# Edge counts in eight tiles per turn over all 105 turns, with 32-bit tables for TensorE's registers

## The diff under test

The tables from which TensorE loads its registers become 32-bit numbers. The tiles' slots and due numbers stand in rows of 12 words of 4 bytes instead of 16 of 2 bytes; the table of due groups moves to a free part of another tile, eight words per turn. TensorE masks the loaded numbers with 1023 before it waits on them. The edge tiles per turn go from 10 to 8 (`CB`), so that the count takes all 105 turns instead of 84, and the places in SBUF for key comparisons from 5 to 4 (`CR`).

```diff
--- before.py
+++ after.py
@@ -22,7 +22,6 @@
 F16 = mybir.dt.float16
 I32 = mybir.dt.int32
 I16 = mybir.dt.int16
-U16 = mybir.dt.uint16
 ALU = mybir.AluOpType
 ACT = mybir.ActivationFunctionType
 AX = mybir.AxisListType
@@ -42,7 +41,8 @@
 KS = 14
 ROW_BIT = 15
 DIGIT = 11
-ROW16 = 16
+ROW = 12
+WHOLE = 1023
 
 
 def gnn_program(nc, x, src, dst, edge_type, weights, biases, beta, out):
@@ -108,11 +108,11 @@
     CG = NB // JB
     CW = JB * RB
     assert CG <= 8 - XB and CW <= 512 and SLOTS * D <= 512
-    CB = 10
-    CR = 5
+    CB = 8
+    CR = 4
     CTURNS = -(-NT // CB)
     CQ = CTURNS * CB
-    assert (L - 1) * TURNS < CTURNS < L * TURNS and CB % CR == 0 and CQ + CR < KW
+    assert (L - 1) * TURNS < CTURNS <= L * TURNS and CB % CR == 0 and CQ + CR < KW
     PARTS = [[] for _ in range(BODY)]
     for n in range(CG * CB):
         PARTS[n * BODY // (CG * CB)].append((n // CG, n % CG))
@@ -201,6 +201,7 @@
         pick = part(TC * PW).rearrange("p (c g) -> p c g", c=TC)
         wordt = part(TC * P)
         assert used[0] <= NK * ET
+        banks_due = b7[:, 0:NT]
         keyb = blk[:, 0:ET // 2].bitcast(BF16)
         pos, posi, word = key1[:, 0:ET], blkt[:, 0:ET], key2[:, 0:ET].bitcast(I32)
         most = max(CP, EP)
@@ -230,13 +231,12 @@
 
         ltri = oh[:, 0, :]
         shiftw = oh[:, 1, :]
-        spots = x0st[:, :, :].rearrange("p u w -> p (u w)").bitcast(U16)
-        steps_of = spots[:, 0:NT // PAIRS * ROW16].rearrange("p (k w) -> p k w", w=ROW16)
+        spots = x0st[:, :, :].rearrange("p u w -> p (u w)").bitcast(I32)
+        steps_of = spots[:, 0:NT // PAIRS * ROW].rearrange("p (k w) -> p k w", w=ROW)
         slot_at, tile_due = steps_of[:, :, 0:PAIRS], steps_of[:, :, PAIRS:PAIRS + PAIRS // SLOTS]
-        banks_due = spots[:, NT // PAIRS * ROW16:(NT // PAIRS + CTURNS) * ROW16].rearrange(
-            "p (k w) -> p k w", w=ROW16)[:, :, 0:CB]
-        assert PAIRS + PAIRS // SLOTS <= ROW16 and CB <= ROW16 and CQ == NT and HW % CB == 0
-        assert (NT // PAIRS + CTURNS) * ROW16 <= 2 * (X0 - 2) * G3
+        assert GT <= WHOLE and CG * MB <= WHOLE and WHOLE & WHOLE + 1 == 0
+        assert PAIRS + PAIRS // SLOTS <= ROW and CB <= ROW and CQ == NT and CB % 4 == 0
+        assert NT // PAIRS * ROW <= (X0 - 2) * G3
         spare = oh[:, 2:8, :].rearrange("p u d -> p (u d)")
         x0 = [x0st[:, q, :] for q in range(X0 - 2)] + [spare[:, 0:G3], spare[:, G3:2 * G3]]
         iota_r = iota_w[:, 0:RB]
@@ -328,15 +328,15 @@
             both = nc.values_load_multi_w_load_instructions(
                 steps_of[0:1, k, 0:PAIRS + PAIRS // SLOTS], engines=[mybir.EngineType.PE], min_val=0, max_val=(GR - 1) * D,
                 skip_runtime_bounds_check_because="steps_of holds D times a tile's number modulo GR, and tiles due from 1 "
-                                                  "to GT, made in this program as 16-bit numbers without a sign")[1]
+                                                  "to GT, made in this program")[1]
             return both[0:PAIRS], both[PAIRS:]
 
         def banks_at(k):
 
             return nc.values_load_multi_w_load_instructions(
-                banks_due[0:1, k, :], engines=[mybir.EngineType.PE], min_val=0, max_val=CG * MB,
+                banks_due[0:1, bass.ds(k * CB, CB)], engines=[mybir.EngineType.PE], min_val=0, max_val=CG * MB,
                 skip_runtime_bounds_check_because="banks_due holds CG times a group's number from 1 to MB, made in this "
-                                                  "program as 16-bit numbers without a sign")[1]
+                                                  "program")[1]
 
         def reg_wait(eng, s, value):
 
@@ -489,9 +489,8 @@
                 if k < 2:
                     nc_.tensor_scalar(blkt[:, halves(k)], ps[:, 5 + k, 0:HW], float(D), None, ALU.mult)
                 elif k < 4:
-                    rows = slice((k - 2) * (HW // CB), (k - 1) * (HW // CB))
-                    nc_.tensor_scalar(banks_due[:, rows, :], ps[:, 3 + k, 0:HW].rearrange("p (k q) -> p k q", q=CB),
-                                      float(CG), float(CG), ALU.mult, ALU.add)
+                    nc_.tensor_scalar(banks_due[:, halves(k - 2)], ps[:, 3 + k, 0:HW], float(CG), float(CG),
+                                      ALU.mult, ALU.add)
                 elif k < 6:
                     step(nc_.tensor_tensor(tile[:, halves(k - 4)], iota_s[:, halves(k - 4)],
                                            ps[:, 4 + 3 * (k - 4), 0:HW], ALU.subtract))
@@ -1068,7 +1067,7 @@
                     if cells and u == 0:
                         ready = banks_at(TURNS * l + i)
                     if t == 0:
-                        reg_wait(pe, s_seq, due[u % PAIRS // SLOTS] + GT * l)
+                        reg_wait(pe, s_seq, (due[u % PAIRS // SLOTS] & WHOLE) + GT * l)
                         pe.wait_ge(s_oh, i * (BODY // SLOTS) + (first // SLOTS + n + 1))
                         pe.wait_ge(s_add, i * BODY + (first + u + SLOTS))
                     mm = pe.matmul(ps[0:RB, 6 + n % 2, t * D:(t + 1) * D], oh[:, u % U, 0:RB], grow[:, bass.ds(at[u % PAIRS], D)],
@@ -1079,7 +1078,7 @@
                         k = i * CB + (CB * TURNS * l + q)
                         if c == 0:
                             pe.wait_ge(s_co, k + 1)
-                            reg_wait(pe, s_cz, ready[q])
+                            reg_wait(pe, s_cz, ready[q] & WHOLE)
                         mm = pe.matmul(ps[:, c, 0:CW], cl[:, q % CR, c * P:(c + 1) * P], cr[:, q % CR, :],
                                        start=False, stop=False, skip_group_check=True)
                         if c == CG - 1:
```

## What the kernel has to compute

```python
def gnn(edge_index, edge_type, x, weights, biases):      # L = 3 layers
    dest, src = edge_index
    out = x
    for l in range(3):
        X = jnp.einsum('ne,ref->rnf', out, weights[l])
        msg = X[edge_type, src] + biases[l][edge_type]
        hidden = segment_sum(msg, dest, num_segments=3125)
        out = relu(hidden) if l < 2 else hidden
    return out

def attention(x, beta, edge_index):                      # self loops added again
    row, col = edges + loops
    alpha = beta * sum(x[row] * x[col]) / (norm[row] * norm[col])
    alpha = softmax of alpha over the edges of each row
    return segment_sum(alpha[:, None] * x[col], row)

x = layernorm(x + gnn(...)); x = layernorm(x + attention(x, ...))
```

## Baseline

| what | value |
|---|---|
| time, median of 3 runs | 4087.6 us (4086.78 to 4088.33) |
| the profiled execution | 4089.7 us |
| its span | 4087.9 us |
| mean granted clock of TensorE | 0.832 |
| busy: TensorE, VectorE, ScalarE, GpSimd | 70%, 67%, 20%, 63% |
| GpSimd's gathers | 2418, 946 ns each, 2288.1 us |

### Its profile

One profiled execution on the slowest core, in us unless ns is written; L12 is line 12 of the kernel. 1 busy time (PEld: TensorE's weight loads), 2 busy tenths in 40 slices (PEclk: granted clock), 3 DMA queues, 4 the chain that ended last, 5 costly groups with the idle time before them and its releaser, 6 DMA issues.

```text
span 4087.9 us, 54943 instructions
## 1 busy us (share of the span) xinstructions
PE 2880.1 (70%) x14075; PEld 1870.6 (46%) x14077; DVE 2724.8 (67%) x9147; ACT 820.6 (20%) x1995; POOL 2588.1 (63%) x2738
## 2 busy tenths in 40 slices
PE   7799966766676677766767677777775444446998
PEld 4455544444444444444444444444443333334776
DVE  9998876666666567666666666766664333336999
ACT  2588801001000100100100100000010000003665
POOL 0677757777777772777777777447777777771000
PEclk9899978888888889888888888888886555557999
DMA  4100013433433344343343343343334222223664
GB/s 155 53 2 2 2 43 77 84 76 73 86 79 72 81 83 162 82 80 74 80 81 76 74 84 78 98 151 77 72 84 81 53 53 53 53 53 103 189 191 142
DMA packets 373872, 336.29 MB, mean 82 GB/s; under 512 B 262034, under 2 KB 326090, under 8 KB 373448
## 3 DMA queue, kind: packets, MB, share of 16 engines
q0 software_dynamic: 87104, 158.80, 18.6%
q1 hardware_dynamic: 83112, 113.25, 8.3%
q10 hardware_dynamic: 203360, 60.73, 6.1%
HBM read 225.44 MB, written 107.13 MB: 81 GB/s over the span
## 4 chain that ended last, share of the span: by engine, by line
POOL 44%; PE 25%; issue 17%; DVE 10%; DMA 3%; ACT 0%; SPq 0%; DVEq 0%; POOLq 0%; ACTq 0%
POOL region L952 44%; PE ps L1029 9%; PE ps L1074 4%; PE ps L1083 4%; DMA region<-x_of_type,arrays 3%; PE ps L1144 3%; PE ps L1114 2%; PE ps L1172 2%; DVE region L622 1%; DVE region L394 1%; DVE region L556 1%; DVE region L734 1%; DVE arrays L428 1%; DVE region L557 1%; DVE arrays L439 1%
## 5 line engine op out<-in xcount | busy, mean ns | idle before, releaser
L952 POOL DMA_INDIRECT region<-x_of_type,arrays x2418 | 2288.1, 946 | 902.2 <-issue 720.2
L1074 PE MATMUL ps<-region,oh 128*102 x5040 | 1149.6, 333 | 926.6 <-SPq L854 538.5
L1074 PEld LDWEIGHTS ps<-region,oh 128*102 128x102 f32 x5040 | 953.3, 211 | 1513.9 <-issue 1260.3
L551 DVE TENSOR_SCALAR oh<-iota_w,arrays 128x102 f32<-128x102 f32 x2528 | 727.7, 289 | 1260.2 <-PE ps L1074 1242.3
L1083 PE MATMUL ps<-region 128*128 128x510 f16 x4200 | 1415.6, 426 | 178.7 <-issue 168.2
L622 DVE TENSOR_TENSOR region<-region,ps 102x128 f32 x2520 | 710.9, 282 | 4.1 <-issue 3.7
L1083 PEld LDWEIGHTS ps<-region 128*128 128x128 f16 x4200 | 449.7, 107 | 256.3 <-issue 201.0
L1241 ACT COPY region<-ps 128x510 f32<-128x510 f32 x155 | 89.8, 580 | 2321.9 <-PE ps L1083 2321.4
L556 DVE TENSOR_SCALAR region<-ps,arrays 128x640 f16<-128x640 f16 x844 | 458.9, 544 | 0.0
L935 POOL DMA_INDIRECT scattered_edges<-region x304 | 295.9, 973 | 208.2 <-DVE shiftcol L458 110.5
L557 DVE TENSOR_SCALAR region<-ps,arrays 128x510 f16<-128x510 f16 x844 | 399.1, 473 | 0.0
(11 more groups left out here) (216 smaller groups left out, 1439.2 us busy)
## 6 DMA issues: line engine op xcount, KB each, us to landing
edge_counts<-region ACTq DMA_DIRECT2D x155, 255.0 KB
region<-x_of_type,arrays POOLq DMA_INDIRECT x2418, 2.5
arrays<-edge_counts SPq DMA_DIRECT2D x40, 960.0 KB, 5.2
x_of_type<-region SPq DMA_DIRECT2D x50, 576.0 KB, 2.8
edge_absent<-region ACTq DMA_DIRECT2D x155, 127.5 KB
region<-edge_absent SPq DMA_DIRECT2D x40, 480.0 KB, 4.3
x_of_type<-x0st SPq DMA_DIRECT2D x51, 192.0 KB, 1.8
scattered_edges<-region POOLq DMA_INDIRECT x304
```

The lines of the kernel that those rows point to most:

```text
L551: ins = nc_.tensor_scalar(oh[:, t % U, 0:RB], iota_r, rowf[:, t % NT:t % NT + 1], None, ALU.is_equal)
L952: pool.indirect_dma_start(out=grow[:, t % GR * D:(t % GR + 1) * D], out_offset=None, in_=xt, in_offset=bass.IndirectOffsetOnAxis(ap=gix[:, ...
L1074: mm = pe.matmul(ps[0:RB, 6 + n % 2, t * D:(t + 1) * D], oh[:, u % U, 0:RB], grow[:, bass.ds(at[u % PAIRS], D)], start=True, stop=True)
```

## Expected

GpSimd's gathers were taken to set the pace of the layers. The sum was 4087.6 + 26 (late square root) - 3 (faster stores) - 3 (shorter layer ends) = 4107.6 us, range 4097 to 4115.

## Timing with the edit

The edit cost 0.56% of the run time.

The changed kernel takes 4109.1 us (median, 4104.14 to 4114.53) where the kernel before, timed with it, takes 4086.84 us (4085.44 to 4088.33): 22.3 us or 0.56% slower, ratio 1.0056 with a 95% interval of 1.0045 to 1.0067. The profiled execution spans 4109.5 us, 21.6 us more than before, at a mean granted clock of 0.867 instead of 0.832.

The account below looks back on a forecast made before the run.

Parts of the forecast that it names:

- gathers set the pace of the layers: Through the three layers: GpSimd's gathers set the pace, 75.6 us in every 100, with key comparisons beside them and without.
- register loads and the tables lie in slack: TensorE in the layers: fewer register loads, at most 6 us of issue at a time, fall into slack except behind last gathers.
- The delay of the root: ScalarE after the last layer: square root at 3752 instead of 3726.20, 26 us late, less 3 us for faster stores.
- the mask loads hang on the last store too: After the last layer: SyncE's loads of the absent-edge mask wait for the last store, so nothing behind can hide the delay.
- the ends of layers 0 and 1 would each get 1 to 2 us shorter: Behind the last gather of each of the first two layers: 1 to 2 us gained each, 3 us together.

## Afterwards

### Why the prediction was right

It said 4107.6 us, 4097 to 4115, slower with a chance of 0.93; measured were 4109.1 us.

**The main cause.** Counting eight edge tiles per turn in all 105 turns instead of ten in the first 84 moves the last group's counts from 3101.72 us to 3707.17 us, the end of the last layer. From the first copy of these counts to ScalarE's table load are 39.3 us, which used to run under the gathers and now begin 8 us behind the last of them. Turning the sums and VectorE's work up to the variance still run beside them, to 3727.9 us; the other 18.5 us, and the table load of 1.28 us behind them, delay the square root with nothing to hide them. The square root runs 21.5 us later (3747.72 instead of 3726.20), and the span is 21.6 us longer. Two runs show it from both sides. With only ScalarE's copying of the last group held back to the end of the last layer, and nothing else changed, the kernel before went from 4086.95 to 4105.67 us. With the last group's ten stores made three groups earlier (they then carry another group's counts), the changed kernel went from 4109.1 to 4091.23 us; the kernel before took 4086.84 and 4086.95 us beside these two. So about 18 of the 22.3 us are the stores. Of the 4.3 us left, 2.4 are the longer end of the third layer, where TensorE waits for ScalarE's last five copies, and 1.3 the load of the square root's table, which used to lie 580 us earlier.

**That gathers set the pace of the layers, whatever comparisons run beside them:** right. GpSimd's gathers are busy 75.63 us of every 100 with eight, ten or no edge tiles per turn, and the third layer's take 1006.3 us without comparisons beside them and 1006.2 us with them.

**That register loads and the tables lie in slack:** right as far as it can be measured. With only the new tables and masks the kernel took 4088.35 us, ratio 1.0004 with an interval of 0.9994 to 1.0013, which leaves room for up to 5 us.

**The delay of the root, 26 us less 3 us for quieter queues:** right in mechanism and nearly in size. The last counts were ready at 3707.17, not 3709, and the 42.0 us of copies, mask and stores became 39.3 us, 2.7 us less once no gathers were on the DMA engines. The root came 21.5 us late where 23 were forecast.

The Trainium skill, "TensorE: Matmul & The Clock Gate", in "Architectural detail: the array is 16× 32×32, not 1× 128×128", states that ScalarE's and VectorE's queues are strictly first in, first out, and only TensorE may pull its weight loads forward. The trace agrees: VectorE waited 20.16 us for a square root of 0.25 us whose inputs had been there since 3727.9 us, because stores stood ahead of it in ScalarE's program.

**That the mask loads hang on the last store too:** right. With the last group's stores given to SyncE the kernel took 4100.94 us. The root was in time, at 3728.6 us, but TensorE stood 7.02 us in its first score until the mask had landed.

**That the ends of layers 0 and 1 would each get 1 to 2 us shorter, 3 us together, with eight edge tiles and fewer register loads instead of ten:** wrong, nothing came in sum. From the last gather to the turning of the sums are, before, 11.42 us in layer 0 and 11.34 us in layer 1 (in the last layer, without comparisons, 9.0), and after, 10.85 and 12.05 us. VectorE makes a pair of comparisons per edge tile; the first of each pair is counted in these windows (window and length, VectorE busy and count, clock, DMA share, GB/s), before:

```profile
1544.60:1556.02 11.42, 2.72 (x5) 1.00 0.04 11
2621.17:2632.51 11.34, 2.72 (x5) 1.00 0.04 12
```

and after:

```profile
1545.98:1556.83 10.85, 2.18 (x4) 1.00 0.32 74
2621.38:2633.43 12.05, 2.17 (x4) 0.86 0.09 16
```

One pair of comparisons less stands in each end. In layer 0 the end became 0.57 us shorter, about half of what the pair's two instructions take (0.54 + 0.47 us), and the gathers before it took 0.8 us more (1008.9 from first to last instead of 1008.1). In layer 1 the end became 0.71 us longer, at a granted clock of 0.86 where the kernel before had 1.00. Why the clock was lower there no run shows. The kernel in which SyncE issued the last stores, the same up to there, took 12.24 and 11.74 us for these ends, the first at a clock of 1.00. So the step's gain of 3 us measured 0.1 us the other way: a pair less did not shorten the ends by more than they vary from one execution to the next. VectorE's and TensorE's rows at the end of layer 0, before:

```profile
1552.52 0.59 PE L1083 MATMUL ps<-region 128*128 128x510 f16 x2
...
1554.42 0.54 DVE L556 TENSOR_SCALAR region<-ps,arrays 128x640 f16<-128x640 f16 x1
1554.88 0.47 DVE L557 TENSOR_SCALAR region<-ps,arrays 128x510 f16<-128x510 f16 x1
...
1555.67 0.29 DVE L622 TENSOR_TENSOR region<-region,ps 102x128 f32 x1
1556.01 4.09 PEld L1103 LDWEIGHTS ps<-ident,region 102*128 102x128 f32 x28 [3.39 <-DVE region L622]
```

and after:

```profile
1553.75 0.38 PE L1082 MATMUL ps<-region 128*128 128x510 f16 x1
...
1554.81 0.54 DVE L555 TENSOR_SCALAR region<-ps,arrays 128x640 f16<-128x640 f16 x1
1555.27 0.47 DVE L556 TENSOR_SCALAR region<-ps,arrays 128x510 f16<-128x510 f16 x1
...
1556.49 0.29 DVE L621 TENSOR_TENSOR region<-region,ps 102x128 f32 x1
1556.83 3.35 PEld L1102 LDWEIGHTS ps<-ident,region 102*128 102x128 f32 x20 [3.08 <-DVE region L621]
```

In both kernels TensorE has done its last tile just under 3 us before the turning (2.90 and 2.70 us) and waits for VectorE, which has the last four or five additions to make and one pair of comparisons among them. This part is the same with eight tiles as with ten, and TensorE's register loads are not in it. The two misses, 1.5 us too much at the root and 3 us too much gain in the layers, partly cancel; that the total came within 1.5 us is in part luck.

### What to carry to other kernels

Spreading side work evenly over a longer stretch gained nothing here, where another engine sets the pace, and it moved the end of that work, with the copies, stores and waits that hang on it, to the place where nothing hides them. Before such a change, look for what is queued behind the side work: here the 581 us that ScalarE idled ahead of the square root were the room that this chain had, and the change used all of it and 20 us more. When a chain of stores holds up two consumers on two engines, freeing one only shows the other. A table load that idle time used to hide (1.28 us here) belongs to the price too.

### What was not expected of the hardware

Ten stores of 255 and 127.5 KB took 3.1 to 4.6 us per step on almost empty queues. DMA view of the changed kernel from 3712 to 3748 us:

```profile
DMA packets 6560, 1.96 MB, mean 54 GB/s; under 512 B 6560, under 2 KB 6560, under 8 KB 6560
```

Halving the bytes took little off: five steps of counts last 3733.06 - 3713.16 = 19.9 us, 3.98 us each, and four of the mask 3746.43 - 3733.06 = 13.4 us, 3.34 us each. With gathers on the same DMA engines the whole chain took 42.0 us, without them 39.3 us. So most of a step depends neither on its bytes nor on the load. Both sizes go out in 656 packets a store (3280 for the five of counts and 3280 for the five of the mask), so these rows can't tell a fixed price per store from one per packet.

The Trainium skill, "DMA: Bandwidth & Descriptors", in "Anatomy of one DMA", gives about 2.0 us plus the bytes over 436 KB per us for DMAs issued by GpSimd, and puts most of the fixed part down to the receipt of the written data. An estimate by that page would be 2.6 and 2.3 us for the two sizes. These stores, issued by ScalarE in packets under 512 B, took 3.98 and 3.34 us, and the measurement decides; that the fixed part weighs most agrees.

TensorE came back at the lower of its two levels, 1.2 GHz, where the mask held it up. Windows of the kernel in which SyncE issued the last stores:

```profile
3732.00:3741.00 9.00, 7.14 (x27) 5.31 (x27) 6.12 (x21) 9.00 (x29) 0.00 (x0) 0.50 0.21 44
...
3743.00:3744.00 1.00, 0.00 (x0) 0.00 (x0) 0.00 (x0) 0.00 (x0) 0.00 (x0) 1.00 0.21 43
...
3746.00:3747.00 1.00, 0.00 (x0) 0.00 (x0) 0.00 (x0) 0.00 (x0) 0.00 (x0) 0.50 0.81 226
...
3748.00:3753.00 5.00, 4.49 (x10) 2.47 (x11) 1.16 (x3) 1.44 (x3) 0.00 (x0) 0.55 1.08 353
3753.00:3770.00 17.00, 17.00 (x65) 9.50 (x64) 11.58 (x22) 10.04 (x21) 0.00 (x0) 1.00 0.73 236
```

Before the wait the granted clock was 0.50, and the first pair of score matmuls took 1.49 us. While TensorE stood still the clock first rose to 1.00, then fell back to 0.50. After the wait a pair again took 1.49 us at 0.55, and 0.81 us from 3753 us on at 1.00. In the changed kernel the unit vectors are turned at 0.50 too, but the scores follow without a break, and their first pair took 0.86 us. From the square root to the end this kernel needed 371.8 us and the changed one 361.8 us: 10.0 us more, of which 7.02 are the wait. How much of the rest is the slower clock no run shows.

The times of the changed kernel spread over 10.4 us in eight runs, those of before over 2.9 us in eight and 5.9 us in another 21. The nine store round trips on the way to the end are not the reason: the new tables alone, without late stores, spread over 9.5 us in ten runs, and the kernel with the last copies held back has the same round trips and spread over only 1.8 us in four. All kernels with the new tables spread by 5.8 us or more; whether the tables are the reason stays open.
